# Moving the large DMA issues of two cross-attention stages from SyncE to ScalarE

## What was changed

The stores of keys and context (`keep`, layer 0) and their loads (`load_kept`, layer 3) of all but the first two sequences are issued by ScalarE in place of SyncE. In layer 0 they come behind ScalarE's last key copy, ahead of the copy of the attended sums; in layer 3 behind the copy of the attended sums of the sequence before. Their semaphores, sizes and buffers are as they were; the loads of the context rows and the small transfers stay with SyncE.

```diff
@@ -1799,20 +1799,9 @@
 
         @block.sync
         def _(sp):
-            def load_kept(b, i, after):
-                if after:
-                    sp.wait_ge(av_made.sem, av_made.at(b - 2, N - 1))
-                    sp.wait_ge(ctx_loaded.sem, ctx_loaded.at(b - 1, 31))
+            def load_kept(b, i):
                 sp.dma_start(keys[i][:, :], kept_keys[bass.ds(b, 1), :, :].rearrange("a p n -> (a p) n")).then_inc(ctx_loaded.sem, 16)
                 sp.dma_start(z[i][:, :, :, :].rearrange("p n a c -> p (n a c)"), kept_z[bass.ds(b, 1), :, :].rearrange("a p n -> (a p) n")).then_inc(ctx_loaded.sem, 16)
-
-            def keep(b, i, after):
-                if after:
-                    sp.wait_ge(ctx_kept.sem, ctx_kept.at(b - 1, 31))
-                sp.wait_ge(job_copied.sem, job_copied.at(b, JOBS - 1))
-                sp.dma_start(kept_keys[bass.ds(b, 1), :, :].rearrange("a p n -> (a p) n"), keys[i][:, :]).then_inc(ctx_kept.sem, 16)
-                dst = kept_z[bass.ds(b, 1), :, :].rearrange("a p (n c) -> (a p) n c", n=CHUNKS)
-                sp.dma_start(dst, z[i][:, :, 0, :]).then_inc(ctx_kept.sem, 16)
 
             def load(b):
                 src = core.ctx_rows[bass.ds(b, 1), :, :].rearrange("a s c -> (a s) c")
@@ -1827,9 +1816,9 @@
                 sp.dma_start(dst, row_max[0:2 * n, :]).then_inc(max_loaded.sem, 16)
 
             if reuse:
-                load_kept(0, 0, False)
+                load_kept(0, 0)
                 sp.wait_ge(ctx_loaded.sem, ctx_loaded.at(0, 31))
-                load_kept(1, 1, False)
+                load_kept(1, 1)
                 w.prefetch(sp)
             else:
                 sp.wait_ge(tables_ready.sem, tables_ready.at(0))
@@ -1837,7 +1826,6 @@
                 w.prefetch(sp)
                 sp.wait_ge(z_ready.sem, z_ready.at(0))
                 load(1)
-                keep(0, 0, False)
             load_maxima(0, 0, 0)
 
             def load_sums(b, f):
@@ -1847,16 +1835,12 @@
             def body(b, i, after, more, more2):
                 if after:
                     load_sums(b - 1, 1)
-                    if reuse and more:
-                        load_kept(b + 1, 1 - i, True)
                 if more2 and not reuse:
                     sp.wait_ge(z_ready.sem, z_ready.at(b + 1))
                     load(b + 2)
                 load_maxima(b, i, 1)
                 load_sums(b, 0)
                 if more:
-                    if not reuse:
-                        keep(b + 1, 1 - i, True)
                     load_maxima(b + 1, 1 - i, 0)
 
             body(0, 0, False, True, True)
@@ -2227,8 +2211,24 @@
                     act.wait_ge(weighed.sem, weighed.at(b, f - 1))
                 nc.scalar.copy(oT[:, :], o_ps[:, 0:GROUP]).then_inc(o_copied.sem, 1)
 
+            def load_kept(b, i):
+                act.wait_ge(av_made.sem, av_made.at(b - 2, N - 1))
+                act.wait_ge(ctx_loaded.sem, ctx_loaded.at(b - 1, 31))
+                act.dma_start(keys[i][:, :], kept_keys[bass.ds(b, 1), :, :].rearrange("a p n -> (a p) n")).then_inc(ctx_loaded.sem, 16)
+                act.dma_start(z[i][:, :, :, :].rearrange("p n a c -> p (n a c)"), kept_z[bass.ds(b, 1), :, :].rearrange("a p n -> (a p) n")).then_inc(ctx_loaded.sem, 16)
+
+            def keep(b, i, after):
+                if after:
+                    act.wait_ge(ctx_kept.sem, ctx_kept.at(b - 1, 31))
+                act.wait_ge(job_copied.sem, job_copied.at(b, JOBS - 1))
+                act.dma_start(kept_keys[bass.ds(b, 1), :, :].rearrange("a p n -> (a p) n"), keys[i][:, :]).then_inc(ctx_kept.sem, 16)
+                dst = kept_z[bass.ds(b, 1), :, :].rearrange("a p (n c) -> (a p) n c", n=CHUNKS)
+                act.dma_start(dst, z[i][:, :, 0, :]).then_inc(ctx_kept.sem, 16)
+
             for k in range(JOBS):
                 job(0, 0, k, (t_ps[0][:, 0, :], t_ps[0][:, 1, :], t_ps[1][:, 0, :], t_ps[1][:, 1, :], o_ps, m_ps)[k], False)
+            if not reuse:
+                keep(0, 0, False)
 
             def body(b, i, after, more):
                 for f in range(2):
@@ -2242,9 +2242,13 @@
                                     copy_attended(b, 0, after)
                                 elif after:
                                     copy_attended(b - 1, 1, True)
+                                    if reuse and more:
+                                        load_kept(b + 1, 1 - i)
                             k = JOB_PLACES[f].get((d, place))
                             if more and k is not None:
                                 job(b + 1, 1 - i, k, m_ps, after)
+                                if k == JOBS - 1 and not reuse:
+                                    keep(b + 1, 1 - i, True)
 
             turns(body)(act)
             copy_attended(NB - 1, 1, True)
```

## The program it belongs to

```python
xn = _ln(x, lnx_g, lnx_b)
yn = _ln(y, lny_g, lny_b)              # y = ctx_512, (16, 1444, 64)
q = jnp.einsum('bsc,hcd->bhsd', xn, wq)
k = jnp.einsum('btc,hcd->bhtd', yn, wk)
v = jnp.einsum('btc,hcd->bhtd', yn, wv)
a = jax.nn.softmax(jnp.einsum('bhsd,bhtd->bhst', q, k) * D ** (-0.5), axis=-1)
o = jnp.einsum('bhst,bhtd->bhsd', a, v)
o = o.transpose(0, 2, 1, 3).reshape(x.shape[0], x.shape[1], H * D)
x_out = x + o @ li1_w + li1_b
```

## Baseline

| what | value |
|---|---|
| median of three runs | 4807.97 us |
| profiled execution | 4811.65 us, span 4809.5 us |
| busy over the span | PE 83%, DVE 55%, ACT 38%, POOL 21% |
| steady stretch of the layer 0 stage, 583.40 to 1275.00 us | PE 672.42 of 691.60 us, DVE 425.68, ACT 298.26; granted clock 0.99 |
| steady stretch of the layer 3 stage, 3815.00 to 4661.00 us | PE 807.76 of 846.00 us, DVE 476.42, ACT 341.88; granted clock 0.98 |
| mean DMA share in these stretches | 0.10 and 0.06 |

### Its profile

The page is one execution under the profiler, slowest core; times in us unless marked ns, Lnnn a source line. Parts: engine busy times, 40 slices in busy tenths (PEclk is TensorE's granted clock), DMA queues, the critical chain, the costliest instruction groups (busy, mean ns, idle before and its releaser), DMA issues. The chain is left out here.

```text
span 4809.5 us, 70210 instructions
## 1 busy us (share of the span) xinstructions
PE 3992.3 (83%) x23824; PEld 2048.0 (43%) x23824; DVE 2657.8 (55%) x6059; ACT 1827.2 (38%) x2835; POOL 1000.2 (21%) x994
## 2 busy tenths in 40 slices
PE   5768699999997858999987787786668699999984
PEld 2334344444443333444434445544435344444442
DVE  5756556665644446666645553335546555555546
ACT  2254244444433214554542331223344244444433
POOL 5845222222210021111103300000036110011001
PEclk9889799999997858999998997887789699999996
DMA  1000101010100020000000000121000000000000
GB/s 41 0 6 1 34 27 36 26 29 27 34 29 13 8 25 11 11 8 12 11 21 3 1 5 3 35 49 24 16 9 1 34 21 20 30 20 20 20 17 7
DMA packets 121023, 89.85 MB, mean 19 GB/s; under 512 B 104735, under 2 KB 110175, under 8 KB 119775
## 3 DMA queue, kind: packets, MB, share of 16 engines
q1 hardware_dynamic: 120798, 86.92, 6.6%
HBM read 65.51 MB, written 20.86 MB: 18 GB/s over the span
## 5 line engine op out<-in xcount | busy, mean ns | idle before, releaser
L1956 DVE TENSOR_REDUCE L_cross_score_max_parts<-L_cross_scores 128x1 f32<-128x512 f32 (+1 forms) x1344 | 815.1, 652 | 563.8 <-PE L_cross_scores L2105 555.6
L2222 ACT ACTIVATE L_cross_expsT<-L_cross_scoresT 128x800 f32<-128x800 f32 x768 | 608.3, 835 | 745.3 <-PE L_cross_scoresT L2122 745.1
L2122 PE MATMUL L_cross_scoresT<-L_cross_q,L_cross_keys 64*128 64x400 f32 x3072 | 616.2, 510 | 32.8 <-DMA L_cross_q<-L_cross_max_by_tile 30.7
L2131 PE MATMUL L_cross_attended<-L_cross_expsT,L_cross_z 128*64 128x400 f32 x3072 | 601.5, 513 | 0.0
L2479 DVE TENSOR_REDUCE L_cross_score_max_parts<-L_cross_scores 128x1 f32<-128x512 f32 (+1 forms) x672 | 410.3, 652 | 222.5 <-PE L_cross_scores L2581 216.5
L2714 ACT ACTIVATE L_cross_expsT<-L_cross_scoresT 128x800 f32<-128x800 f32 x352 | 275.5, 835 | 290.3 <-PE L_cross_scoresT L2596 290.3
L2105 PE MATMUL L_cross_scores<-L_cross_keys_half,L_cross_q_half 64*128 64x512 f16 (+1 forms) x1344 | 339.0, 378 | 29.4 <-DVE L_cross_score_max_parts L1956 19.7
L2122 PEld LDWEIGHTS L_cross_scoresT<-L_cross_q,L_cross_keys 64*128 64x128 f32 x3072 | 284.8, 189 | 180.4 <-issue 65.3
L2131 PEld LDWEIGHTS L_cross_attended<-L_cross_expsT,L_cross_z 128*64 128x64 f32 x3072 | 186.7, 136 | 231.1 <-issue 186.4
L2105 PEld LDWEIGHTS L_cross_scores<-L_cross_keys_half,L_cross_q_half 64*128 64x128 f16 x1344 | 92.1, 93 | 435.3 <-DVE L_cross_score_max_parts L1956 299.7
L174 POOL TENSOR_TENSOR L_cross_x_norm_rstd<-L_cross_x_norm_var_eps,_cross_x_norm_minus_half 100x1 f32<-100x1 f32 x48 | 26.7, 556 | 955.5 <-DVE L_cross_x_norm_var_eps L147 955.5
(11 more groups left out here) (703 smaller groups left out, 6740.5 us busy)
## 6 DMA issues: line engine op xcount, KB each, us to landing
L_cross_keys_in_dram<-L_cross_keys SPq DMA_DIRECT2D x16, 768.0 KB, 3.5
L_cross_keys<-L_cross_keys_in_dram SPq DMA_DIRECT2D x16, 768.0 KB
L_cross_ctxT<-ctx_cols SPq DMA_DIRECT2D x32, 361.0 KB, 4.1
L_cross_ctx<-ctx_rows SPq DMA_DIRECT2D x32, 352.0 KB
L_cross_z_in_dram<-L_cross_z SPq DMA_DIRECT2D x16, 384.0 KB, 4.7
L_cross_z<-L_cross_z_in_dram SPq DMA_DIRECT2D x16, 384.0 KB
weights<-L_experts_weights_in SPq DMA_DIRECT2D x1, 3095.0 KB, 10.4
weights<-L_experts_weights_in SPq DMA_DIRECT2D x1, 2562.5 KB, 9.5
```

The costliest lines, as they stand in the source:

```text
L1956: nc.vector.tensor_reduce(top3[:, at, k:k + 1], s_ps[s][:, 0:width], AX.X, ALU.max).then_inc(s_read.sem, 1)
L2122: last = nc.tensor.matmul(t_ps[n % 2][:, s, 0:GROUP], keys[i][on, c * 128:(c + 1) * 128], q[i][on, f * GROUP:(f + 1) * GROUP], start=True, ...
L2131: last = nc.tensor.matmul(o_ps[64 * s:64 * s + 64, 0:GROUP], z[i][:, c, 0, :], p[n % 4][:, s, :], start=(c == 0), stop=(c == STEPS_UNIT - 1))
L2222: nc.scalar.activation(p[n % 4][:, :, :], t_ps[n % 2][:, :, 0:GROUP], ACT.Exp, scale=scale).then_inc(exp_done.sem, 1)
```

## Expected

TensorE was taken to bound both stages; 0 to 5 us added on ScalarE over about 30 sequences against 0 to 3 us saved gave 4808 us, no difference that matters, range 4794 to 4822 us; slower by over 0.3% had chance 0.14.

## Timing with the edit

Run time went up by 0.82%.

The changed kernel takes 4844.27 us (median of 6 runs, 4837.97 to 4848.64), the kernel before 4810.09 us in the same comparison: a ratio of 1.0082, 95% interval 1.0065 to 1.0099. It is about 34 us slower. The profiled execution took 4842.07 us, its span is 4839.9 us.

A forecast was written before the change was run, and what follows sets the result against it.

The forecast's parts named there:

- likewise go out just behind the sums: Layer 3: loads issued just behind the sums, 20 us ahead of the maxima; taking them off SyncE's queue saves 0 to 3 us.
- what the small transfers would gain by having a queue to themselves: Both layers: taking the large transfers out of SyncE's queue frees almost nothing on the path setting the end, 0 to 3 us.
- TensorE bounds both stages: Layers 0 and 3: TensorE is busy for 672 of 692 us and for 808 of 846 us.
- TensorE's wait in layer 0 for the maxima: Layer 0: 10.4 us over 14 times, not made by the stores, issued about 18 us ahead of the next maxima.
- the slack that was counted: ScalarE, both layers: the added issue time and delays fit without holding TensorE; 0 to 5 us added over about 30 sequences.
- the copy behind the two issues: Layer 0, ScalarE: the copy of the attended sums comes perhaps 0.5 us later, the exponentials behind it shifted less.
- the 0.8 us that was counted: Layer 3, ScalarE: about 0.9 us of issues push two exponentials back by some 0.8 us, which still fits.
- The slow case that was named: ScalarE issues take three times as long, losing 3 us per sequence; TensorE stands about 1 us in each of 30: 4838 us.

## Afterwards

### Why the prediction was wrong

- **The outcome.** The prediction was no change, 4808 us within 4794 to 4822 us. The change made the kernel 0.8% slower: 4844.27 us against 4810.09 us.
- **The main cause.** In the stage of layer 3 the load of the next sequence's keys and context (768 and 384 KB) is now issued 0.28 us ahead of the small transfer of the softmax sums, where SyncE's program order used to put it 0.90 us behind. The sums then moved only behind the keys: their first packet came 3.03 to 3.69 us after its issue, where it had come after 1.17 to 1.19 us. VectorE, which had the maxima behind the reciprocal of the sums in its program, stood 0.8 to 1.7 us before that reciprocal in each of the 14 turns that load; the maxima came late, TensorE stood 0.36 to 1.32 us for them, and in ten of the 14 turns its granted clock then fell to 0.50 for some 3.4 us. The stage grew by 32.7 us, the whole kernel by 34 us. Turning those two issues round in the kernel before, with nothing on ScalarE, gave 4880.44 us against 4804.73 us; leaving the load on ScalarE but issuing it 5 us behind the sums gave 4803.36 us; leaving the load ahead of the sums and only moving VectorE's reciprocal behind two maxima gave 4802.59 us.
- **The step that failed** was that in layer 3 the loads "likewise go out just behind the sums", so that moving them would change nothing but who issues. The wait for the sums stands nowhere in its account, so it was put at nothing; it came to 16.8 us of VectorE over 14 turns. That the load went behind was a property of SyncE's single program. ScalarE makes the copy that the sums are read from and goes straight on to its own issue (in one turn at 4270.76 us, the copy ending at 4271.01 us), while SyncE has to be released by that copy first (4271.04 us). The prediction looked for what the small transfers would gain by having a queue to themselves and never asked which order would be lost.
- **What held.** TensorE bounds both stages (before, busy for 749.54 of 771.39 us and for 750.06 of 779.80 us), and TensorE's wait in layer 0 for the maxima, which a small DMA brings into the query tile, was not caused by the large transfers: it was 9.6 us over 14 times after, 10.4 us before. ScalarE had the slack that was counted. In layer 0 the copy behind the two issues came about 0.5 us later, as forecast, and with the stores alone on ScalarE the kernel took 4805.76 us, ratio 1.0006. In one turn of layer 3 the exponentials came 0.26 us later behind their copy (idle 0.77 against 0.51 us), less than the 0.8 us that was counted.
- **The slow case that was named**, ScalarE losing 3 us a turn to issues three times as long, gave 4838 us. That this lies near the measured time is luck: the two issues of a turn took 0.34 us each there, not 3 us together. With the same issues on ScalarE and only VectorE's reciprocal put behind two maxima the kernel took 4802.59 us.
- **How the loss divides.** Over 14 turns the stage grew by 32.7 us: 13.4 us in which TensorE was idle, and 19.3 us more busy time for the same 4288 matmuls, most of it from the lower clock: ten stretches of some 3.4 us at half the clock are about 17 us of lost work, by estimate. More than half of the price of these holes is thus paid behind them.
- The Trainium skill, "DMA: Bandwidth & Descriptors", section "Issuing engines are not separate DMA queues", says that transfers of all issuing engines run on the same 16 DMA engines and that issuing from several saves only sequencer time. The traces fit this: the sums, in a queue of their own (q1), moved only behind the keys that ScalarE had issued on q10.

### What to carry to other kernels

Before an issue is moved to another engine, list what its old place in the queue guaranteed: a small transfer whose result is soon needed must still start ahead of a large one. Put the large transfer where no short one is due, here 5 us behind the small one, or put work between the small transfer and the instruction that needs it. A queue of its own did not protect the small transfer.

### What the runs showed of the hardware that was not expected

- A transfer of ten small packets on SyncE's queue began 3.03 to 3.69 us after its issue, not 1.17 to 1.19 us, when ScalarE's queue had been given a load 0.28 us earlier. As far as the packets show, which carry no engine, the transfers moved in the order of their issue across the two queues, in 14 turns of layer 3 and 15 of layer 0. In layer 3 the sums were issued between the two transfers of the load and moved between them: of the 256 packets 113 to 128 of the keys and 0 to 45 of the context had started. In layer 0 they were issued behind both stores and moved behind nearly all of them (all 128 packets of the keys and 1436 to 1500 of the 1536 of the context). The Trainium skill, "DMA: Bandwidth & Descriptors", section "Queues, rings and completion order", says that a DMA engine takes turns between the queues packet by packet, a packet being at most 64 descriptors. If a packet of the trace is one descriptor, each of 16 engines has 8 of the keys and 96 of the stored context, by estimate. In layer 3 the page's rule then fits too, with the keys as one packet; in layer 0 the sums would have slipped in among the context by it. There they did not, and the measurement decides. Whether the sums waited at the engines or before them, these runs do not tell.
- Idle stretches of 0.96 and 0.20 us on TensorE were followed by a granted clock of 0.50 (1.2 GHz) from about 4278.6 to 4282 us. The length of the hole does not foretell it: in another turn of the changed kernel 0.97 us was followed by a clock of 1.00 over the next 8 us (first row below, from 4386.30 us), in a third 0.36 us by a mean of 0.79 (second row). In these rows the granted clock is the third number from the end.

```profile
4386.30:4394.30 8.00, 7.41 (x47) 4.53 (x48) 5.26 (x9) 2.00 (x3) 0.00 (x0) 1.00 0.00 0
4439.30:4447.30 8.00, 7.43 (x37) 3.69 (x36) 4.50 (x8) 2.45 (x4) 0.00 (x0) 0.79 0.00 0
```

What decides between the two stays open.
